# A graph network's table of message bucket numbers, held as bytes in place of 32-bit words

### What is the reference?

```python
def rgcn_conv(x, src, dst, etype, W, root, bias):
    msg = x[src]
    seg = dst * r + etype
    sums = segment_sum(msg, seg, num_segments=n * r)
    cnt = segment_sum(ones, seg, num_segments=n * r)
    h = (sums / maximum(cnt, 1.0)[:, None]).reshape(n, r, -1)
    return einsum('nrf,rfo->no', h, W) + x @ root + bias
u = relu(rgcn_conv(x, src, dst, edge_type, W1, root1, b1))
u = relu(rgcn_conv(u, src, dst, edge_type, W2, root2, b2))
u = rgcn_conv(u, src, dst, edge_type, W3, root3, b3)
out = layernorm(x + u)
```

### Which lines change?

The table holds unsigned bytes. VectorE writes it once (line 1378, from f32 in PSUM), and TensorE reads it in the message stage of each layer. A bucket number lies in 0 to 199. The tables that stand behind it in SBUF may lie at other addresses.

```diff
         idx_st = sb("idx_st", [P, NB, CH], I32)
-        tile_bucket = sb("tile_bucket", [1, 3, TA3], I32)
+        tile_bucket = sb("tile_bucket", [1, 3, TA3], U8)
         super_win = sb("super_win", [1, NS], I32)
```

### What does the profiler show before the change?

One profiled execution on the slowest core, in us unless ns is written; L12 is line 12 of the kernel. 1 busy time (PEld: TensorE's weight loads), 2 busy tenths in 40 slices (PEclk: granted clock), 3 DMA queues, 4 the chain that ended last, 5 costly groups with the idle time before them and its releaser, 6 DMA issues.

```text
span 4693.6 us, 107364 instructions
## 1 busy us (share of the span) xinstructions
PE 3614.0 (77%) x27568; PEld 2900.4 (62%) x27569; DVE 3208.5 (68%) x8264; ACT 1801.6 (38%) x4389; POOL 2402.4 (51%) x2369
## 2 busy tenths in 40 slices
PE   3589888988976666666668778788778778777876
PEld 1546655656645555555545777775777776777775
DVE  8958777777877777777765665665665665665666
ACT  0015554544521111111113334664333665333665
POOL 2877777777227777777740002772001774000775
PEclk9559888988987778787878999999999999999999
DMA  1111111111023222222331776773776764677676
GB/s 44 37 47 52 48 51 47 47 49 45 8 59 79 75 77 78 76 77 76 79 43 59 214 214 196 203 205 102 214 213 201 203 203 123 191 215 211 194 204 173
DMA packets 675286, 555.19 MB, mean 118 GB/s; under 512 B 160663, under 2 KB 586837, under 8 KB 675230
## 3 DMA queue, kind: packets, MB, share of 16 engines
q0 software_dynamic: 111712, 277.47, 20.8%
q1 hardware_dynamic: 563518, 277.07, 20.6%
HBM read 309.23 MB, written 245.08 MB: 118 GB/s over the span
## 4 chain that ended last, share of the span: by engine, by line
PE 31%; POOL 23%; issue 22%; DVE 19%; DVEq 3%; DMA 1%; ACT 1%; POOLq 0%; ACTq 0%; SPq 0%
PE ps L831 16%; POOL slot_rows L640 12%; PE ps L834 12%; POOL y_sb L651 11%; DVE mid L1631 5%; DVE mid L1647 5%; DVE a_code L1627 2%; DVE iota_h L1627 2%; DVEq L1647 1%; DMA y_sb<-in_x_dram,idx_st 1%; DVE mid L1560 1%; DVEq L402 1%; DVE y_sb L1292 1%; DVE y_sb L1262 0%; PE ps L922 0%
## 5 line engine op out<-in xcount | busy, mean ns | idle before, releaser
L663 POOL DMA_INDIRECT mid<-msgs,block_idx x750 | 724.1, 965 | 1521.9 <-DMA msgs<-mid 1265.1
L831 PE MATMUL ps<-mid 128*128 128x128 f32 (+3 forms) x7668 | 1153.0, 295 | 192.2 <-DVE mid L1647 187.5
L675 ACT ACTIVATE mid<-ps 100x50 f32<-100x50 f32 (+3 forms) x1869 | 760.7, 420 | 1107.2 <-PE ps L834 646.6
L831 PEld LDWEIGHTS ps<-mid 128*128 128x128 f32 (+3 forms) x7668 | 830.7, 175 | 366.3 <-issue 320.3
L651 POOL DMA_INDIRECT y_sb<-in_x_dram,idx_st x808 | 791.9, 980 | 419.3 <-issue 249.6
L640 POOL DMA_INDIRECT slot_rows<-y_sb,row_st x784 | 868.1, 1107 | 264.5 <-issue 237.2
L834 PE MATMUL ps<-y_sb,mid 128*128 x6552 | 786.8, 278 | 229.6 <-DVE mid L1631 222.8
L834 PEld LDWEIGHTS ps<-y_sb,mid 128*128 128x128 f32 x6552 | 748.6, 192 | 269.6 <-issue 269.5
L1647 DVE TENSOR_SCALAR mid<-iota,slot_lo,slot_w 128x128 f32<-128x128 f32 x2250 | 654.4, 365 | 347.2 <-PE ps L831 325.2
L834 PE MATMUL ps<-y_sb 128*128 128x193 f32 x1616 | 441.2, 429 | 267.0 <-DVE mid L1560 186.7
L834 PEld LDWEIGHTS ps<-mid 100*128 100x128 f32 (+2 forms) x1884 | 354.7, 210 | 387.3 <-ACT mid L675 211.3
(11 more groups left out here) (250 smaller groups left out, 3469.4 us busy)
## 6 DMA issues: line engine op xcount, KB each, us to landing
msgs<-mid SPq DMA_DIRECT2D x819, 256.0 KB, 2.6
y_sb<-slot_rows SPq DMA_DIRECT2D x101, 268.0 KB, 3.0
y_sb<-in_edge_attr_dram SPq DMA_DIRECT2D x54, 256.0 KB
y_sb<-in_x_dram,idx_st POOLq DMA_INDIRECT x808, 2.5
slot_rows<-y_sb,row_st POOLq DMA_INDIRECT x784
mid<-msgs,block_idx POOLq DMA_INDIRECT x750, 3.7
y_sb<-in_edge_attr_dram SPq DMA_DIRECT2D x44, 224.0 KB
mid<-codes SPq DMA_DIRECT2D x204, 8.0 KB
```

The costliest lines, as they stand in the source:

```text
L663: nc.gpsimd.indirect_dma_start(out=rows[:, s % RB, :], out_offset=None, in_=msg_blocks, in_offset=bass.IndirectOffsetOnAxis(ap=block_idx[: ...
L675: return nc.scalar.activation(o, i, func, **kw)
L831: return nc.tensor.matmul(o, a, b, start=False, stop=False, skip_group_check=True)
```

### How long did it take before?

| | |
|---|---|
| median of 3 runs | 4693.31 us (4690.52 to 4697.14) |
| the profiled execution's own time | 4695.39 us |
| its span in the trace | 4693.6 us |
| busy: TensorE | 3614.0 us, 77% |
| busy: VectorE | 3208.5 us, 68% |
| busy: GpSimd | 2402.4 us, 51% |
| busy: ScalarE | 1801.6 us, 38% |
| message matmuls (`ps<-y_sb,mid`) | 6552 records, 786.8 us |

### Did it help?

The edit cost 20.4% of the run time.

With bytes in the table the kernel takes 5647.97 us (median of four runs, 5645.49 to 5652.01) against 4692.91 us before (median of four): a ratio of 1.2035, 95% interval 1.2014 to 1.2056. It is slower by 955 us, or 4.68 us for each of the 204 quads of the three message stages (a quad is four tile groups, served by one load of 16 bucket numbers).

What follows compares the result with a forecast made beforehand. TensorE was taken to bound the message stages, with 222.8 us idle between quads. If 0.1 us a load were all size, at most 0.1 x 204 = 20 us goes; a quarter was expected, giving 4688 us, 4630 to 4710.

Steps and rivals of the forecast that it cites:

- within 0.2%: Whole run: the outcome that the time stays within 0.2% of the kernel before, chance 0.46.
- bounds the message stage: Message stage, three layers: TensorE bounds it; between quads its stream holds the 16-number load, idle 1.09 to 1.14 us.
- writing the table does not matter: VectorE's table write: happens once, as three one-partition operations, each under 0.49 us.
- the 0.49 us that the prediction set as their bound: VectorE's table write: time of a 128x512 pick, under which each of the three operations was to stay.
- The price is mostly one of the trip, not of the size.: Register loads in TensorE's stream: six words cost about 1.0 us, sixteen about 1.1 us, read from the gaps.
- The prediction's way to a slower kernel: Message-stage loads: bytes fetched or widened one by one, 0.2 us more in each of 204, 4734 us; slower had chance 0.18.
- The 222.8 us of idle time: TensorE between quads, three layers: 199 gaps, 4.7% of the run, called all that the change can touch.
- A byte load that moves several registers in one access: Message-stage loads: would take up to half the gap away, 4582 us; faster had chance 0.36.

### Why was the prediction wrong?

The forecast was 4688 us, 4630 to 4710, with "within 0.2%" as the likeliest outcome; measured were 5647.97 us.

**The main cause.** The load that brings sixteen bucket numbers into TensorE's registers costs by the element when they are bytes. One load instruction, once for each quad of four tile groups, took 5817 ns with bytes and 1548 ns with words, as the rows of the load itself show; 4.27 us times 204 loads is 871 of the 955 us by which the kernel became slower. With the old table of words at its old place and only the load changed to read each word's low byte, the kernel took 5649.63 us, the same as with the whole change (5647.97), so nothing else in the change moves the time by more than the runs differ among themselves.

**What held.** That the load of bucket numbers stands in TensorE's own stream between two quads and bounds the message stage was right: the idle time there grew from 229.6 to 820.8 us and is now all "issue". That writing the table does not matter was right too: three operations of 523 ns before, of 524 ns after. They are not under the 0.49 us that the prediction set as their bound.

**The step that failed: "The price is mostly one of the trip, not of the size."** It compared two gaps, 1.1 us for a load of sixteen words and about 1.0 us for one of six, and took the gap for the load. The load of sixteen starts while the matmuls of the quad ahead still drain: about 0.8 us of it lay under them, and the next matmul followed about 0.4 us after its end. The loads' own rows differ by far more than 0.1 us. In the kernel before, from the first message stage on, sixteen words (`tile_bucket`) took 1548 ns and six (`super_win`) 930 ns:

```profile
L838 PEldq TENSOR_LOAD <-tile_bucket x207: 737/1548/2436, 2545.1 to 4333.5; - x104
L838 PEldq TENSOR_LOAD <-super_win x126: 815/930/1506, 2888.9 to 4665.3; - x126
```

In the message stage the medians were 302 ns for one word, 567 ns for four in a row and 1548 ns for sixteen in a row, so about 83 ns for each further word: size was most of the price even with words, and from the gap it could not be seen. This is no law for every place. By it six words would take 717 ns, and no load of six in the relational stage took less than 815. What else sets a load's time was not measured. The rows of the two tables were in the trace of the kernel before under the load's line, and I did not read them; alone they would have told the price of words, but not that of bytes, which no instruction of the kernel before loaded.

**The prediction's way to a slower kernel was the right mechanism at a twentieth of its size.** Its sentence on bytes fetched one by one gave 0.2 us more in each load and 4734 us. It was 4.27 us more. The 222.8 us of idle time, which the prediction called all that the change can touch, bounded only what could be gained. The runs measured 364 ns a byte in loads of sixteen, 366 ns in loads of four, 361 ns for 16-bit numbers in loads of sixteen, and 358 ns for 32-bit words that stand two apart: what was not a run of 32-bit words cost about 0.36 us for each element, near the 0.30 to 0.39 us (median and mean) that a whole load of one word took in the run with sixteen of them. The chance of 0.18 for slower was too low, since nothing in the rows spoke for bytes being fetched together. A byte load that moves several registers in one access, held possible for the fast side, shows in none of these runs.

The Trainium skill's page "DMA: Bandwidth & Descriptors", section "Latency and other measured facts", gives a floor of some 600 ns for `tensor_load`, without saying from which memory. The trace does not agree for register loads from SBUF: one word took 302 ns. The Trainium skill's page "Runtime: NRT & Kernel Launch", section "Instruction fetch mechanics", says that such a load, which the page describes as one from HBM, costs about 200 ns a register even in bulk. No run here loads registers from HBM; for SBUF the rows show both less (83 ns a further word in a row) and more (0.36 us for any other element measured).

**The clock is a smaller part than it looks.** The busy time of the message matmuls rose by 367 us (786.8 to 1154.1) while the granted clock of a stretch in layer 1 fell from 1.00 to 0.78, and idle time rose by 591 us; the two add up to about the loss. But of the 955 us the load's own duration takes 871, so 84 us are left for all else, slower matmuls among it. Most of the matmuls' longer time lies under the next load: in two quads of layer 1 the load now starts 2.5 and 2.7 us before they end, against 0.8 us before. The traces also say where the rest went. Averaged over the quads, a load is 4.24 us longer, the time from its end to the first matmul is 0.36 us in both kernels, and the time from that matmul to the next load grew from 3.02 to 3.47 us. That is 0.45 us a quad, or 92 us by these means, in which TensorE issues matmuls whose median record grew from 275 to 421 ns. That the clock fell without any byte in the table is shown by the run with the sixteen words of a quad in sixteen single loads, where the matmuls took 1224.3 us busy at a clock of 0.70; with four loads of four words, and less idle time, the clock stayed at 0.98 in the same stretch. So it came with the idle time and not with the bytes; what else goes along with that idle time was not parted from it.

### What carries over to other kernels?

Keep a table from which TensorE loads registers in 32-bit words that follow one another, and load many with one instruction; narrowing it saves SBUF and here cost 0.36 us in place of 0.1 us for each number read. Price such a load by its own rows in the trace, not by the gap around it: part of it lies hidden under queued work, and when it grows, all of the growth may come out, as the 4.27 us of a load did in the 4.68 us that each quad lost. Splitting a load is not free either: with the sixteen numbers of a quad in four loads of four in place of one, the kernel became 232 us slower with words and 121 us slower with bytes.

### What did the runs show of the hardware?

- A register load from SBUF by TensorE, medians of the message stage: 302 ns for one word, 567 ns for four in a row, 1548 ns for sixteen in a row; 0.36 us for each byte, each 16-bit number, and each word that stands two apart. Single loads of one size scatter, as four words from 326 to 986 ns.
- In both kernels the first matmul of a quad came 0.36 us after the load's end, yet the page before put 222.8 us of the idle time down to VectorE. With the longer load, which in one quad ends at 2715.8 us where VectorE's last pick ends at 2713.37, the same gap was called "issue".
- Loads that follow one another do not overlap: sixteen single words took 8.5 us in a quad, 0.53 us each. Over all quads the load itself is 0.39 us on average (302 ns in the median), and of the 0.17 us between two loads the register computation is 0.05 us; what fills the rest the profile does not show.
